# A vision tower on one core: where h and the gated values are turned, and the order around it

**Profiler page.** The page is one execution under the profiler, slowest core; times in us unless marked ns, Lnnn a source line. Parts: engine busy times, 40 slices in busy tenths (PEclk is TensorE's granted clock), DMA queues, the critical chain, the costliest instruction groups (busy, mean ns, idle before and its releaser), DMA issues. The chain is left out here.

```text
span 1580.9 us, 34287 instructions
## 1 busy us (share of the span) xinstructions
PE 1491.3 (94%) x10882; PEld 1399.4 (89%) x10882; DVE 979.9 (62%) x2510; ACT 921.7 (58%) x3299; POOL 121.5 (8%) x246
## 2 busy tenths in 40 slices
PE   7799999999999999999999999999999999885881
PEld 6699999999999999999999999999999999873780
DVE  6766666665666666666666666666666654375776
ACT  4466666666666666666666666666666656672330
POOL 2000000000000000000000000000000000000000
PEclk9899999999999999999999999999999999998995
DMA  9422222222222222222222222222221111159007
GB/s 211 103 67 64 60 63 55 60 63 65 65 65 65 65 65 60 60 59 61 60 60 64 65 65 61 59 62 56 60 63 30 30 32 32 64 191 352 38 2 325
DMA packets 116177, 124.42 MB, mean 79 GB/s; under 512 B 67498, under 2 KB 98594, under 8 KB 115106
## 3 DMA queue, kind: packets, MB, share of 16 engines
q1 hardware_dynamic: 115202, 123.12, 26.9%
q10 hardware_dynamic: 928, 0.69, 0.2%
HBM read 85.61 MB, written 38.13 MB: 78 GB/s over the span
## 5 line engine op out<-in xcount | busy, mean ns | idle before, releaser
L737 ACT ACTIVATE ffn<-ffn 128x196 f32<-128x196 f32 x1024 | 327.8, 320 | 206.9 <-PE ffn L607 206.8
L607 PE MATMUL ffn<-x_t_hi,pat_w_hi 128*128 128x392 f32 x1024 | 358.2, 350 | 1.4 <-DVE x_t_lo L892 1.4
L607 PE MATMUL ffn<-x_t_hi,pat_w_lo 128*128 128x392 f32 x1024 | 348.4, 340 | 0.0
L607 PE MATMUL ffn<-x_t_lo,pat_w_hi 128*128 128x392 f32 x1024 | 348.2, 340 | 0.0
L607 PEld LDWEIGHTS ffn<-x_t_hi,pat_w_hi 128*128 128x128 f32 x1024 | 192.3, 188 | 5.5 <-DVE x_t_lo L892 1.5
L607 PEld LDWEIGHTS ffn<-x_t_lo,pat_w_hi 128*128 128x128 f32 x1024 | 193.0, 188 | 1.2
L737 ACT ACTIVATION_READ_ACCUMULATOR ffn<-ffn 128x1 f32 x1024 | 192.8, 188 | 0.0
L607 PEld LDWEIGHTS ffn<-x_t_hi,pat_w_lo 128*128 128x128 f32 x1024 | 192.4, 188 | 0.0
L535 PE MATMUL gen<-qkvu_w_hi,h_t_hi 128*98 128x512 f32 (+1 forms) x512 | 173.5, 339 | 5.2 <-ACT q_t L686 5.0
L535 PE MATMUL gen<-qkvu_w_hi,h_t_lo 128*98 128x512 f32 (+1 forms) x512 | 172.9, 338 | 0.0
L535 PE MATMUL gen<-qkvu_w_lo,h_t_hi 128*98 128x512 f32 (+1 forms) x512 | 172.7, 337 | 0.0
(11 more groups left out here) (222 smaller groups left out, 2853.2 us busy)
## 6 DMA issues: line engine op xcount, KB each, us to landing
raw<-in_x_dram SPq DMA_DIRECT2D x752, 56.0 KB, 2.0
h_dram<-h SPq DMA_DIRECT2D x128, 98.0 KB
x_dram<-shared SPq DMA_DIRECT2D x31, 392.0 KB
pat_nat<-x_dram SPq DMA_DIRECT2D x124, 98.0 KB
process_nat<-ocess_input_weights_dram SPq DMA_DIRECT2D x8, 1024.0 KB, 4.8
process_t<-h_dram SPq DMA_DIRECT2D x8, 896.0 KB, 10.6
out_dram<-process_t SPq DMA_DIRECT2D x8, 896.0 KB, 5.9
h_early<-h_dram SPq DMA_DIRECT2D x4, 896.0 KB, 12.1
```

The lines of the kernel that those rows point to most:

```text
L607: last = pe.matmul(fb[f % FFN_BANKS][:, 0:T2], a[:, d, f * P:(f + 1) * P], b[:, d, :], start=n == 0, stop=n == 3 * s.halves - 1)
L737: last = act.activation(cols, cols, ACT.Gelu, accum_out=gelu_sum[:, par, at:at + 1])
```

**Starting point.**

| | before |
|---|---|
| time, median of 3 | 1583.21 us (1582.3 to 1583.65) |
| profiled execution, own time | 1582.65 us |
| its span in the profile | 1580.9 us |
| PE busy, whole span | 1491.3 us (94%) |
| PE / DVE / ACT busy in 400 to 1200 us | 800.0 / 492.3 / 501.9 us |
| granted clock of TensorE there, share of full | 1.00 |
| DMA share there | 24%, 63 GB/s |
| PE waited for g_t_lo before Wo, whole span | 3.2 us, once |

**Computes.**

```python
h = patches @ W.T + b + pos                       # 64 x 196 x 256
n = layernorm(h)
q, k = relu(n @ Wq.T) / 4, relu(n @ Wk.T) / 4
v, u = n @ Wv.T, silu(n @ Wu.T)
kv  = einsum('bhlk,bhlv->bhkv', k, v)             # 16 heads of 16
g   = srms_norm(einsum('bhlk,bhkv->bhlv', q, kv)) * u    # the gated values
h2  = h + g @ Wo.T
x2  = layernorm(h2)
acts = gelu(x2 @ input_patterns.T).mean(over tokens)     # 2048 patterns
# the route: top_k of acts, two small layers with gelu and top_k, one 256-word row per image
out = h2 + row
```

**Modification.** Three of the tower's turnings change places, and the order follows.

- h: VectorE turns the feature-side h in 32 x 32 blocks (`runs_of_h`), SP stores the blocks to DRAM and loads them back with tokens on partitions; `turn_h` and the copy out of PSUM stay only for the first pair.
- g: SP stores it and loads it as runs; VectorE turns it, ScalarE and VectorE split it from SBUF. The last pair keeps the turn on TensorE.
- SP issues the pixels of the last channel behind these trips.
- Five FFN tiles of a pair instead of two come a pair later; the last three pixel splits go into the next pair; Wo writes other PSUM banks.

```diff
@@ order of the steps @@
-        LATE = 2
+        LATE = 5
         ORDER = order(
-            "kvu0 kvu1 q xt F14 kvu2 o0 kvu3 xs F15 kvu4 o1 kvu5 f0 kv o2 keep f1 f2 heads tok f3 b0 f4 b1 f5 turn_g "
-            "f6 b2 f7 wo b3 f8 norm turn_h f9 b4 f10 b5 f11 f12 f13")
+            "kvu0 l3 kvu1 l4 q F11 l5 kvu2 o0 kvu3 F12 kvu4 o1 kvu5 F13 kv F14 F15 xt xs heads keep tok ht f0 b0 f1 f2 "
+            "b1 f3 f4 b2 o2 f5 f6 f7 gt gs f8 hm f9 f10 wo norm")
         FIRST = order(
             "O0 kvu0 O1 kvu1 O2 q B0 B1 p0 B2 kvu2 B3 B4 kvu3 B5 p1 kvu4 o0 kvu5 p2 kv o1 o2 p3 heads tok p4 b0 b1 "
-            "p5 turn_g b2 wo b3 p6 norm turn_h p7 b4 b5")
+            ... heads tok ht p4 b0 b1 p5 b2 gt gs p6 hm p7 wo norm")
@@ SP @@
+            def by_feature_group(dram, j):
+                return dram[j].rearrange("(t r) (g f) -> g r t f", r=s.run, g=GROUPS)
+            def store_runs_of_h(p, j):
+                sp.wait_ge(h_blocks, 2 * p)
+                for g in range(GROUPS):
+                    sp.dma_start(by_feature_group(h_dram, j)[g],
+                                 h_runs[g * BLOCK:g * BLOCK + s.run]).then_inc(h_stored, 16)
+            def load_h(p, j):
+                sp.wait_ge(h_stored, 16 * GROUPS * p)
+                sp.dma_start(h[:, j], by_tile(h_dram, j)).then_inc(h_in, 16)
+            def load_runs(p, j, stored, dram, landed):
+                sp.wait_ge(stored, 16 * (p + 1))
+                for g in range(GROUPS):
+                    sp.dma_start(runs[g * BLOCK:g * BLOCK + s.run], by_feature_group(dram, j)[g]).then_inc(landed, 16)
+            def serve_pair(i, j, pixels=True):
+                p = 2 * i + j
+                if pixels:
+                    load(2 * i + j + 4, j, range(CHANS - 1))
...
+                if not is_last:
+                    store_work(p, j, g_made, g_dram, g_stored)
+                    store_runs_of_h(p + 1, (j + 1) % 2)
+                    load_runs(p, j, g_stored, g_dram, g_in)
+                    load_h(p + 1, (j + 1) % 2)
+                if pixels:
+                    load(2 * i + j + 4, j, range(CHANS - 1, CHANS))
+                store(i, j)
+                if not is_last:
+                    store_work(p, j, x2_made, x2_dram, x2_stored)
+                    load_runs(p, j, x2_stored, x2_dram, x2_in)
@@ TensorE @@
-            def turn_h(i, j):
+            def first_turn_h():
@@ turn_g @@
+                if isinstance(p, int) and p == LAST:
+                    turn_tokens(p, g_made, g_turned, TOK)
@@ wo @@
                 pe.wait_ge(g_low, 2 * p + 2)
                 for img in range(PAIR):
+                    if img == 1 and not (isinstance(p, int) and p == LAST):
+                        pe.wait_ge(h_t_made, 2 * p + 3)
@@ VectorE @@
             def h_moments(i, j):
...
+                dve.wait_ge(h_in, 16 * p)
+            def runs_of_h(i, j):
...
+                for m in range(s.halves):
+                    dve.wait_ge(h_t_made, 2 * p + m + 1)
+                    dve.transpose(h_runs[:, :, m::2], windows(h_t[:, m])).then_inc(h_blocks, 1)
-            def turn_x2(p):
+            def turn_runs(p, landed, turned, high_before, low_before, before):
+                dve.wait_ge(landed, 16 * GROUPS * (p + 1))
...
+                    dve.transpose(turned_runs[:, m], runs[:, :, m::2]).then_inc(turned, 1)
```

More of the change, by code:

```diff
@@ L154, in tower @@
         patch = [sb(f"patch_{n}", [P, s.ksubs, T2], F32R) for n in ("hi", "lo")]
-        h_t = sb("h_t", [P, s.halves, T2])
+        h_t = sb("h_t", [P, s.halves, T2 + BLOCK - s.run])
+        h_runs = sb("h_runs", [P, s.blocks, s.halves * BLOCK])
         h_ts = [sb(f"h_t_{n}", [P, s.halves, T2], F32R) for n in ("hi", "lo")]
-        h = sb("h", [T, PAIR, 2, D])
+        h = sb("h", [T, 2, PAIR, 2, D])
         h2 = sb("h2", [T, 2, PAIR, 2, D])
@@ L168, in tower @@
         turning = pat_nat[:].rearrange("p t d -> p (t d)")
-        x2_runs = turning[:, 0:TURN_WORDS].rearrange("p (t f) -> p t f", t=s.blocks)
-        x2_t = turning[:, TURN_WORDS:2 * TURN_WORDS].rearrange("p (h t j) -> p h t j", h=s.halves, t=s.blocks)
+        runs = turning[:, 0:TURN_WORDS].rearrange("p (t f) -> p t f", t=s.blocks)
+        turned_runs = turning[:, TURN_WORDS:2 * TURN_WORDS].rearrange("p (h t j) -> p h t j", h=s.halves, t=s.blocks)
         bias_nat = sb("bias_nat", [P, 2, s.halves])
@@ L210, in tower @@
                 at = 0 if m == 4 else m * D
-                groups.append(("mat", [mat_nat[:, m, e, d * P:(d + 1) * P] for e in range(s.halves)],
+                groups.append(("mat", [half_columns(mat_nat[:, m, e], d) for e in range(s.halves)],
                                [t[:, d, at:at + D] for t in dst]))
@@ L230, in tower @@
         pixels_turned, newton_step, scale_made = sem("pixels_turned"), sem("newton_step"), sem("scale_made")
-        patch_low, h_low, stats_made, moments_made = sem("patch_low"), sem("h_low"), sem("stats_made"), sem("moments_made")
+        patch_low, h_low = sem("patch_low"), sem("h_low")
+        stats_made = [sem(f"stats{n}_made") for n in range(2)]
+        moments_made = [sem(f"moments{n}_made") for n in range(2)]
         gate_made, kv_masked, head_sq_made = sem("gate_made"), sem("kv_masked"), sem("head_sq_made")
@@ L279, in order @@
                     for step in text.split()]
-        LATE = 2
+        LATE = 5
         ORDER = order(
-            "kvu0 kvu1 q xt F14 kvu2 o0 kvu3 xs F15 kvu4 o1 kvu5 f0 kv o2 keep f1 f2 heads tok f3 b0 f4 b1 f5 turn_g "
-            "f6 b2 f7 wo b3 f8 norm turn_h f9 b4 f10 b5 f11 f12 f13")
+            "kvu0 l3 kvu1 l4 q F11 l5 kvu2 o0 kvu3 F12 kvu4 o1 kvu5 F13 kv F14 F15 xt xs heads keep tok ht f0 b0 f1 f2 "
+            "b1 f3 f4 b2 o2 f5 f6 f7 gt gs f8 hm f9 f10 wo norm")
         FIRST = order(
-            "O0 kvu0 O1 kvu1 O2 q B0 B1 p0 B2 kvu2 B3 B4 kvu3 B5 p1 kvu4 o0 kvu5 p2 kv o1 o2 p3 heads tok p4 b0 b1 "
-            "p5 turn_g b2 wo b3 p6 norm turn_h p7 b4 b5")
+            "O0 kvu0 O1 kvu1 O2 q B0 B1 p0 B2 kvu2 B3 B4 kvu3 B5 p1 kvu4 o0 kvu5 p2 kv o1 o2 p3 heads tok ht p4 b0 b1 "
+            "p5 b2 gt gs p6 hm p7 wo norm")
         FINAL = order(
[L289 to L292, removed]
+            "kvu0 kvu1 q F11 kvu2 kvu3 F12 kvu4 kvu5 F13 kv F14 F15 xt xs heads keep f0 f1 f2 f3 f4 f5 turn_g f6 f7 f8 "
+            "wo f9 f10 norm f11 f12 f13 f14 f15 turn_x keep_last")
+        for steps, kinds in ((ORDER, (("f", FFN - LATE), ("o", CHANS), ("b", 3))), (FINAL, (("f", FFN),)),
+                             (FIRST, (("o", CHANS), ("b", 3), ("O", CHANS), ("B", s.ksubs), ("p", 8)))):
             for kind, count in kinds:
@@ L295, in tower @@
         assert [n for what, n in ORDER if what == "F"] == list(range(FFN - LATE, FFN))
+        assert [n for what, n in ORDER if what == "l"] == list(range(3, s.ksubs))
         LAST = s.pairs - 1
@@ L316, in run_pair @@
                     continue
+                if what == "l":
+                    if "b" in steps:
+                        steps["b"](2 * i + j + 1, (j + 1) % 2, n)
+                    continue
                 if what not in steps:
@@ L325, in run_pair @@
                     steps[what](2 * i + j - 1)
+                elif what in ("gt", "gs"):
+                    steps[what](2 * i + j)
                 elif what in "ob":
@@ L328, in run_pair @@
                         steps[what](2 * i + j + 2, j, n)
-                elif what in ("tok", "turn_h"):
+                elif what in ("tok", "ht", "hm"):
                     if j == 0:
@@ L367, in _, with load @@
         def _(sp):
-            def load(p, j):
-                for c in range(CHANS):
+            def load(p, j, chans=range(CHANS)):
+                for c in chans:
                     sp.wait_ge(pixels_turned, CHANS * (p - 2) + c + 1)
@@ new lines, in load_h, with store_work @@
+            def load_h(p, j):
+                sp.wait_ge(h_stored, 16 * GROUPS * p)
+                sp.dma_start(h[:, j], by_tile(h_dram, j)).then_inc(h_in, 16)
+            def store_work(p, j, made, dram, stored):
+                sp.wait_ge(made, 2 * p + 2)
+                sp.dma_start(by_tile(dram, j), work).then_inc(stored, 16)
+            def load_runs(p, j, stored, dram, landed):
+                sp.wait_ge(stored, 16 * (p + 1))
+                for g in range(GROUPS):
+                    sp.dma_start(runs[g * BLOCK:g * BLOCK + s.run], by_feature_group(dram, j)[g]).then_inc(landed, 16)
@@ L391, in turn_x @@
-                runs = x2_dram[j].rearrange("(t r) (g f) -> g r t f", r=s.run, g=GROUPS)
-                for g in range(GROUPS):
-                    sp.dma_start(x2_runs[g * BLOCK:g * BLOCK + s.run], runs[g]).then_inc(x2_in, 16)
+                is_last = isinstance(p, int) and p == LAST
+                if not is_last:
[3 more added lines that the diff above has]
+                    load_h(p + 1, (j + 1) % 2)
@@ L395, in _ @@
+                if pixels:
[4 more added lines that the diff above has]
```

(107 more changed lines are left out.)

90 lines of the change are left out of this document (43 added, 47 removed).

**Forecast.** TensorE never idles in the steady part, so its work sums to the pair time and only what leaves or stalls it counts: 1583 - 49 (turns) + 6 (Wo waits) + 8 (first pairs) = 1548 us, range 1534 to 1576.

**Effect.** Run time went up by 0.99%.

| | before | after |
|---|---|---|
| median, timed side by side | 1583.43 us (6 runs) | 1599.38 us (6 runs, 1593.11 to 1602.99) |
| ratio | 1 | 1.0099, 95% interval 1.0079 to 1.0119 |
| profiled execution, span | 1582.65, 1580.9 us | 1597.92, 1596.2 us |
| one pair in the steady part | 41.51 us | 41.64 us (mean of 20, 41.46 to 41.86) |
| PE / DVE / ACT busy, 400 to 1200 us | 800.0 / 492.3 / 501.9 us | 770.3 / 534.4 / 481.9 us |

The pair time is taken from the start of one `kv` product to the next; before the change it is 41.51 us, a little less than the 41.6 given above. The page after: the busy times; the DMA packets; the group of the first Wo matmuls, whose last field is the time TensorE stood idle before them and why.

The account below looks back on a forecast made before the run.

Parts of the forecast that it names:

- eleven FFN tiles: TensorE's cover while g travels: eleven tiles of 66 matmuls at 0.18 us, from 801.8 to 813.6 us.
- strongest way to the other side: g lands 2 us later in each pair: 62 us in all, 1604 us; slower by over 0.2% had chance 0.09.
- The gain of 49 us: Turns of g and h leave TensorE: 0.71 and 0.89, 1.6 us a pair, in 31 of 32 pairs.
- Wo waits 0 to 1 us; I take 0.2 a pair: TensorE's wait for g before the Wo product in steady pairs; 6 us over the kernel.
- 10.6 us from g made to its last half split: g's trip: made at 802.57, about 0.4 later now, landing near 811, turned 812.2, both halves split 813.6 us.
- 0.4 was taken: g made about 0.4 us later than before, since the x2 split stands ahead of the squares.
- 3.6 us after the first issue: Landing of g's four loads, first issue to landing 3.6 us, as for x2.
- 10 us of wait at the first pair's Wo where 3 were: First pair has no FFN tiles to fill g's trip; with h in the next pair, plus 8 us.
- 1 us for h in the next: A little wait for h in the second pair, counted within the plus 8 us.
- VectorE, ScalarE and the x2 trip have room: Both engines have room; the x2 trip, seven us long, has over ten us to spare.
- h's trip hides: h's trip and its statistics end near 818.7 us, kvu0 near 819.2: hidden, barely.

**Why the prediction was wrong.**

The change sends h and g through DRAM and VectorE instead of turning them on TensorE, and eleven FFN tiles are to keep TensorE busy until g is back for the product with Wo. The forecast was 1548 us (1534 to 1576), with 0.09 on slower; the kernel took 1599.38 against 1583.43 us, a ratio of 1.0099 [1.0079, 1.0119]. Its strongest way to the other side said that stores of h and loads of g slow each other, or SP comes late, and g lands 2 us later in each pair, 1604 us. The first half of that is what came, at 1.3 us in the loads instead of 2; SP was not later than the estimate had it.

**The gain of 49 us was right.** Taking the two turns off TensorE was priced at 0.71 and 0.89 us a pair from the distances between matmuls. With g's trip kept and h turned on TensorE again, a steady pair took 40.8 us against 41.51 before: 0.7 for g. With h's trip kept and g turned on TensorE again it took 40.9: 0.6 for h, and 0.25 more for which a slower turn of g from every other word accounts. With both trips a pair comes to 41.51 - 1.6 + 1.5 of wait + 0.2 of restart = 41.6, and 41.64 were measured.

**The failed step is "Wo waits 0 to 1 us; I take 0.2 a pair".** Wo waits 1.5 us in the mean steady pair (29.7 us in 20 waits between 400 and 1200 us), and restarting costs 0.2 more. Where the estimate had 10.6 us from g made to its last half split, the pair shown took 11.9. g was made 0.55 us later after the heads' first matmul than before the change, where 0.4 was taken, so 0.15 came from the start. SP issued the first of g's loads 4.2 us after g was made, as estimated; the landing was not as estimated. It had been taken from the x2 loads, which ran alone, as 3.6 us after the first issue; it was 4.9. With h's trip taken out, the DMA engines were done with g's loads 3.3 us after the first issue, as for x2 before the change; so these 1.3 us come with h's trip and not with g's own. The eleven FFN tiles that TensorE works on meanwhile end at the very time at which g was forecast to be ready, so every tenth of lateness is a tenth of wait. A sum with no slack, built on a transfer timed alone, could not bear a range that ends at 1 us of wait.

**The main cause of the outcome is that two trips share one window.** SP issues h's stores between g's store and g's loads, and both trips use the DMA engines at once. Either trip alone hides fully in the steady pairs: with only g's the kernel took 1566.17 us, with only h's 1567.17, both with TensorE busy all the 800 us of the steady part. With both it takes 1599.38. From g made to its last half split it is 12.0 us in the mean with both trips and 10.1 with g's alone: 1.2 of these 1.9 us are the later issue of g's loads, the rest is the loads, which with g's trip alone had landed before VectorE was free for them. The later issue was in the forecast, the slower loads were not. The order on SP picks who is late. With g's loads issued first the wait at Wo vanished from the steady pairs, h landed late instead, TensorE waited at the q and kvu2 products, and the kernel took 1591.83 us. When in addition eight pixel loads no longer ran beside h's load, that load took 1.0 us less in the mean and the kernel took 1563.32 us, 1.3% faster than the one before the change. The pixels moved alone, with h's stores still ahead of g's loads, gave 1597.92 us. The kernels of 1591.83 and 1563.32 us move the same bytes; so it is not their amount that sets the time, but what goes beside and ahead of the transfer that is waited for. The Trainium skill, "DMA: Bandwidth & Descriptors", section "Issuing engines are not separate DMA queues", says that transfers run on the same 16 DMA engines and interleave, whoever starts them. The traces agree with the interleaving for one issuer, SP: g's loads took 4.9 us among h's transfers; a second issuer was not tried in the steady part.

**The first pair waited a little longer than forecast.** The forecast had 10 us of wait at the first pair's Wo where 3 were, and 1 us for h in the next: plus 8. Measured: 13.5 us where 3.2 were, 10.3 more. SP was still issuing pixels until 58.4 us, 2.2 us after g was made at 56.15. Against this stands a wait of 5.0 us for q, in the second pair before the change, that is gone after it. Turning only this first g on TensorE gave back 4.6 us by the medians, which is not clear of the noise, and not 10: the second pair then waited 3.7 us at Wo instead of 1.7, and its Wo matmuls ran at the lower clock and took 2.3 us longer.

**The sum, set right.** Turns gone -49; idle time of TensorE in all 142.4 us instead of 89.6, +52.8 (before Wo 59.7 instead of 3.2, less the 5.0 for q; the rest is small); thirty-one restarts of about 0.23 us, +7; the Wo matmuls of two pairs at the lower clock behind waits of 1.9 and 2.0 us, 4.4 us each instead of 2.9, +3. That is +13.8 us, of the 15.3 us by which the profiled span grew; the remaining 1.5 us was not traced. That VectorE, ScalarE and the x2 trip have room held: no steady pair waited for x2. That h's trip hides held too, in this order: in the steady part TensorE never waited for h, and VectorE three times, 0.3 us at most.

**What is settled and what is not.** That each trip hides alone, and that the order of issue and what runs beside decide, was shown by runs. No run kept the order and took away only the sharing, so for g the split between the two, 1.2 us of later issue and the rest in the loads, is read from traces. How the DMA engines share time among transfers was not measured beyond the landings. In the best order a pair still takes 40.66 us where the work alone is 39.9; the rest is the wait at the kvu2 product, 0.5 us, and the restart behind it, and was not removed.

**What to carry to other kernels.**

Price a transfer by what runs beside it, not by the same transfer alone, and count from the first thing its issuer must wait for, even if that belongs to another chain. When two hidden trips share a window, try each alone: if both hide and the pair doesn't, look at the order of issue before giving up the change. And where the cover ends just when the data is forecast to arrive, a gain is not yet there: here 1.5 us of wait, 1.3 of them from one load, and 0.2 of restart took back all of 1.6 us. A load's landing is read from the first use only if the user was idle before it; otherwise the use says only by when it had landed.

**What the runs showed of the hardware.**

- A load of 392 KB in 256-byte pieces, issued as four DMAs, landed 3.7 us after the first issue in the mean with nothing beside it (3.6 to 4.0), and 5.0 us with four stores of the same shape just ahead and h's load behind (4.8 to 5.2). A load of 392 KB in one DMA took 3.6 us in the mean with little beside it (3.2 to 4.3) and 4.6 with eight pixel loads right behind it (3.9 to 4.9).
- Packets under 512 bytes went from 67,498 to 168,798, and the DMA share in the steady part from 24 to 42% for 63 and 101 GB/s. The Trainium skill, "DMA: Bandwidth & Descriptors", section "Specifications", names 512 bytes as the least transfer for line rate; these pieces have 256. No run here changed the size of the pieces, so what that limit costs is not shown.
- Turning on TensorE from every other 4-byte word took 0.87 us for eight turns instead of 0.62; the weight loads went from 141 to 216 ns.
- After an idle wait TensorE needs about 0.2 us more than the wait: the gap before Wo was 1.72 us where the profile shows 1.39 idle and the pitch is 0.18, and the 24 matmuls after it took 2.92 instead of 2.84 us. The granted clock stayed at 1.00 from 400 to 1200 us, with a wait of up to 1.7 us in each pair.
- Behind some longer waits the granted clock was lower. In the first pair's wait of 13.5 us it was 0.50 of 2.4 GHz, which is 1.2 GHz, from 62 to 74 us. With the first g turned on TensorE it was 0.50 from 106 to 112 us, behind a wait of 3.7 us, and the 24 matmuls of Wo took 5.2 instead of 2.9 us. In the changed kernel two other pairs, with waits of 1.9 and 2.0 us, show it behind the wait (4.4 us for the 24 matmuls), while a third, also with 2.0 us, does not (2.9 us).
